# Delta rule: the layout of the keys in SBUF, component by component

**Profile.** The page is one execution under the profiler, slowest core; times in us unless marked ns, Lnnn a source line. Parts: engine busy times, 40 slices in busy tenths (PEclk is TensorE's granted clock), DMA queues, the critical chain, the costliest instruction groups (busy, mean ns, idle before and its releaser), DMA issues. The chain is left out here.

```text
span 634.1 us, 9328 instructions
## 1 busy us (share of the span) xinstructions
PE 568.5 (90%) x3423; PEld 332.7 (52%) x3425; DVE 422.2 (67%) x827; ACT 284.5 (45%) x487; POOL 315.0 (50%) x285
## 2 busy tenths in 40 slices
PE   4978889999997999999969958988999997999892
PEld 3746744444446543444327334475577776657561
DVE  5864765777837456777537894679999984346362
ACT  4124555455554345555503643776443421255251
POOL 4522318888893067888940005000899980103253
PEclk9697999999999999999988998999999997698997
DMA  7000000000000110000000000000000000091412
GB/s 182 1 1 1 1 1 1 1 0 1 1 1 0 32 33 2 2 0 1 1 0 1 1 1 0 2 0 1 1 2 1 1 0 4 7 318 53 122 39 59
DMA packets 19250, 13.84 MB, mean 22 GB/s; under 512 B 4555, under 2 KB 17685, under 8 KB 19205
## 3 DMA queue, kind: packets, MB, share of 16 engines
q1 hardware_dynamic: 16709, 10.45, 6.0%
q0 software_dynamic: 1264, 2.26, 1.3%
q10 hardware_dynamic: 1232, 0.53, 0.3%
HBM read 9.05 MB, written 4.71 MB: 22 GB/s over the span
## 5 line engine op out<-in xcount | busy, mean ns | idle before, releaser
L780 DVE TENSOR_REDUCE peaks<-bank 128x2 f32<-128x1024 f32 (+1 forms) x80 | 91.3, 1141 | 59.4 <-PE bank L927 47.5
L677 ACT ACTIVATE probs<-bank 128x1024 f32<-128x1024 f32 (+1 forms) x80 | 78.4, 1022 | 59.1 <-PE bank L967 48.9
L1094 POOL TENSOR_TENSOR prob_sums<-prob_sums,probs 128x1024 f32<-128x1024 f32 x32 | 75.7, 2366 | 6.5 <-ACT probs L677 5.0
L985 PE MATMUL bank<-probs,values 128*64 128x512 f32 (+1 forms) x320 | 78.8, 607 | 0.0
L2104 POOL TENSOR_TENSOR dr_asked<-dr_state,queries 128x512 f32<-128x512 f32 x32 | 48.9, 1528 | 49.6 <-ACT dr_state L1679 49.3
L800 DVE RECIPROCAL centered<-squared 128x256 f32<-128x256 f32 x32 | 55.0, 1735 | 21.6 <-ACT squared L689 21.6
L1091 POOL TENSOR_TENSOR prob_sums<-probs 128x1024 f32<-128x1024 f32 x16 | 38.1, 2379 | 56.0 <-ACT probs L677 56.0
L1679 ACT ACTIVATE dr_state<-bank 128x256 f32<-128x256 f32 x64 | 24.6, 384 | 47.6 <-DVE dr_padded L1805 39.3
L1974 PE MATMUL bank<-dr_xn,identity 128*128 128x256 f32 x128 | 41.4, 405 | 0.8 <-DVE dr_xn L1818 0.6
L1971 PE MATMUL bank<-dr_state,identity 128*128 128x256 f32 x128 | 38.9, 385 | 1.9 <-DVE queries L1788 1.0
L1099 POOL TENSOR_TENSOR prob_sums<-prob_sums,probs 77x1024 f32<-77x1024 f32 x16 | 37.9, 2370 | 0.3
(11 more groups left out here) (462 smaller groups left out, 1206.3 us busy)
## 6 DMA issues: line engine op xcount, KB each, us to landing
sorted_rows<-blank_rows SPq DMA_DIRECT2D x1, 1080.0 KB, 12.9
x_wkv<-in_L_xattn_Wkv SPq DMA_DIRECT2D x2, 512.0 KB, 6.2
rt_in<-in_L_ffn_rt_gate SPq DMA_DIRECT2D x1, 1024.0 KB, 6.4
rt_in<-in_L_ffn_rt_up SPq DMA_DIRECT2D x1, 1024.0 KB, 9.0
token_out<-blank_rows SPq DMA_DIRECT2D x1, 960.0 KB, 9.9
slot_rows<-sorted_rows SPq DMA_DIRECT2D x3, 288.0 KB, 3.9
x_rows<-in_x ACTq DMA_DIRECT2D x1, 512.0 KB, 4.1
x_wq<-in_L_xattn_Wq SPq DMA_DIRECT2D x1, 512.0 KB, 3.9
```

The costliest lines, as they stand in the source:

```text
L677: a(probs[0:w, n % 2, kt, :, :], bank[0:w, at:at + 2, :], ACT.Exp).then_inc(sem("probs_ready"), 1)
L780: v.tensor_reduce(target, source, AX.X, ALU.max).then_inc(sem("max_taken"), 1)
L985: ins = mm(bank[at, OUT, :], values[0:w, kt, j * P + hh * DH0:j * P + (hh + 1) * DH0], probs[0:w, n % 2, kt, hh, :], start=kt == 0, stop=k ...
L1094: s.pool(nc.gpsimd.tensor_tensor(total, total, probs[:, side, kt, :, :], ALU.add))
```

**Old kernel.**

| | before |
|---|---|
| median of 3 runs | 635.95 us (633.44 to 639.02) |
| the profiled execution: its time, its span | 636.19 us, 634.1 us |
| VectorE busy | 422.2 us, 67% |
| TensorE matmul busy | 568.5 us, 90% |
| GpSimd busy | 315.0 us, 50% |
| ScalarE busy | 284.5 us, 45% |
| mean granted TensorE clock | 0.947 |

**Computes.**

```python
q = silu(short_conv(x @ Wq.T)); k = silu(short_conv(x @ Wk.T)); v = silu(short_conv(x @ Wv.T))
beta = sigmoid(x @ Wb.T)                       # then by heads; q and k divided by their lengths
def step(S, inp):                              # S: 8 x 8 for each head and batch
    q_t, k_t, v_t, b_t = inp
    v_new = (v_t - einsum('bhd,bhdm->bhm', k_t, S)) * b_t[..., None]
    S = S + einsum('bhd,bhm->bhdm', k_t, v_new)
    o_t = einsum('bhd,bhdm->bhm', q_t, S)
    return S, o_t
S, o = scan(step, S0, (q, k, v, beta))         # over all tokens
```

**Modification.** The tile of keys changes from [partition, chunk, token, component] to [partition, component, chunk, token], the layout that the queries have. The copies that fill it write 512 neighbouring elements instead of elements 32 bytes apart. The two products in the token loop read, for each chunk, eight components that now lie 4096 bytes apart (1024 elements of 4 bytes) instead of side by side. The flat view for the later blocks keeps its size and is made in the new order.

```diff
-        keys8 = sb("keys8", [P, INST, CHUNK, DH])
+        keys8 = sb("keys8", [P, DH, INST, CHUNK])
...
-        keys_flat = keys8[:, :, :, :].rearrange("p i c d -> p (i c d)")
+        keys_flat = keys8[:, :, :, :].rearrange("p d i c -> p (d i c)")
...
-                    a(queries8[:, d, at, :] if n else keys8[:, at, :, d],
+                    a(queries8[:, d, at, :] if n else keys8[:, d, at, :],
                       bank[:, m % 4, :].rearrange("p (c s) -> p c s", s=CHUNK), ACT.Copy
...
-                        v.tensor_copy(keys8[:, b * CHUNKS:(b + 1) * CHUNKS, :, d],
+                        v.tensor_copy(keys8[:, d, b * CHUNKS:(b + 1) * CHUNKS, :],
                                       bank[:, m % 4, :].rearrange("p (c s) -> p c s", s=CHUNK)
...
                 def key(token, b):
-                    return keys8[:, halves[b], token:token + 1, :].to_broadcast(state_shape)
+                    return (keys8[:, :, halves[b], token:token + 1].rearrange("p d i o -> p i o d")
+                            .to_broadcast(state_shape))
```

**After the run.** Change in run time: +3.3%.

| | before | after |
|---|---|---|
| median (4 runs each) | 637.28 us (633.44 to 639.02) | 658.46 us (655.23 to 659.73) |
| ratio to before | | 1.0329, 95% interval 1.0291 to 1.0368 |
| span of the profiled execution | 634.1 us | 653.3 us |
| VectorE busy | 422.2 us | 440.7 us |
| a product with keys: read of the state / update, mean | 425 / 419 ns | 605 / 612 ns |

A forecast was written before the change was run, and what follows sets the result against it. The prediction took VectorE to set the token loop's pace, with almost no idle time. From 636 us it took off 2.5 us for cheaper spreading and added 25 us for stepped reads, giving 659 us, range 640 to 668.

The forecast's parts named there:

- The mechanism of the prediction: Token loop: VectorE, with almost no idle time, pays for stepped key reads; the loop gets 21.5 to 30 us longer.
- That a longer VectorE operation reaches the end: Token loop: VectorE's three state operations (456, 425, 419 ns) set the pace, so whatever one gains or loses reaches the end.
- The price of the read: Token loop: at 0.66 to 0.92 ns an element, each of 128 products reading 256 key elements is 168 to 236 ns longer.
- The loop's forecast of 21.5 to 30 us: Token loop: total lengthening from 128 products with keys, each 168 to 236 ns longer.
- the 25 us taken from the middle: Token loop: the loss entered in the sum, out of a range of 21.5 to 30 us.
- the total of 659 us: Whole kernel: 636 - 2.5 + 25 = 659 us, range 640 to 668; slower by over 1% given 0.82.
- The gain in the spreading: Spreading of keys: eight VectorE copies fall from 1164 to 692 ns, 3.8 us in all, of which 2.5 us is counted.
- the refilling of the banks: Spreading: TensorE must still refill the banks, so only 2.5 us of the 3.8 us gain is counted.
- That GpSimd only has to fit into the longer token: Token loop: GpSimd stays within the longer token; no size given.
- The way to the other side: Token loop, rival: stepped VectorE reads run full rate with the other operand from PSUM; 633.5 us, no separate chance given.
- the 375 ns of the reduce: Stepped SBUF reduce, 128 elements 32 bytes apart: step costs some 84 ns, 0.66 ns an element; the rival calls it something else.

**Why the prediction was right, and where its steps were off.**

**The main cause.** The kernel became 21.2 us slower because VectorE sets the pace of the token loop, and its two products per half and token read 256 key elements each that no longer lie side by side: they went from 425 and 419 ns to 605 and 612 ns. With the same tile, filled the same way, but read side by side, they took 425 and 420 ns again and the kernel 634.3 us, 2.4 us faster than before. The mechanism of the prediction, that VectorE pays for reading with a step and hands it on to the token, is thereby shown, and not only the sum. That the price is one for each element was not tested, as every product reads 256.

**That a longer VectorE operation reaches the end.** Right in the main. The reduce between the products, which does not read the keys, stayed at 456 to 458 ns, VectorE had no idle time to give (1.1 us before the updates, none before the reads of the state), and the stretch from the first update to the last grew by 21.9 us, from 75.5 to 97.4 us. The 128 products alone grew by 24 us (64 times 180 ns and 64 times 193 ns). Of the 0.75 us by which the four products of a token grew, 0.67 us reached the token, which went from 2.41 to 3.08 us: neighbouring instructions overlap in the records, and the starts moved apart by less than the operations grew. About 1.0 us of the 21.9 is not the step's: from 440 to 442 us the profile after has a granted TensorE clock of 0.50, the lower of its two levels, after TensorE had been busy for 1.9 of the 4 us before. VectorE there waits 0.9 us for two matmuls, and the first token takes 4.1 us. The kernel before has a clock of 1.00 throughout this part. The kernels with the read at 8 bytes and with the copies alone had such a stretch too (0.50 for 2 us, and loops 1.2 us longer than before with products as short as before), while those with 32 bytes and with GpSimd side by side had none, so it does not belong to the stepped read.

**The price of the read.** The prediction set two prices as bounds: 0.66 ns an element, from the one reduce that read with a step, and 0.92 ns, from the copies that wrote with one. The lower one fits: with GpSimd reading side by side, 161 to 171 ns on 256 elements are 0.63 to 0.67 ns. The higher one was wrong for a read: writing with a step costs VectorE 472 ns on 512 elements, and reading with one costs some 30% less per element. The loop's forecast of 21.5 to 30 us therefore came out at its lower end, 21.9 us, and the 25 us taken from the middle were the mis-sized term, 3 us too high. Even the 21.9 us is a sum of things that the forecast did not have: it holds some 2.5 us from GpSimd and 1.0 us of lower clock, and lacks the 0.08 us a token that the overlap absorbed. That the total of 659 us fell on the measured 658.5 us is luck: the predicted loss was 22.5 us and the measured one 21.2 us, and the runs of before beside it lay at 637.3 us rather than 636.

**The gain in the spreading.** It was taken as 2.5 us. The copies on VectorE fell to 687 ns (692 foretold), those on ScalarE from 1190 to 594 ns, and the stretch got 2.1 us shorter; with the copies changed alone the kernel was 2.4 us faster (0.8 to 3.9). VectorE's busy time in the copies of keys fell by 3.0 us (8.4 to 5.4 us), and its waits for TensorE's matmuls between them grew by 0.9 us (1.0 to 1.9 us), which is the refilling of the banks that the prediction allowed for. The rest of the 3.8 us, by which the eight durations fell in sum, is overlap of neighbouring records.

**That GpSimd only has to fit into the longer token.** This step missed something. GpSimd does fit: its multiply and its sum, 1566 and 736 ns, stay under a token of 3.1 us. But it also lengthens VectorE's products while it reads with a step itself. With GpSimd reading side by side they were 19 and 22 ns shorter on average, some 2.6 us over the loop. No row of the kernel before shows this, as VectorE read without a step there and its reads of the state in PSUM took 424 to 426 ns whether GpSimd's multiply was under way or not.

**The way to the other side.** The rival was that a stepped read is free when the other operand comes from PSUM, and that the 375 ns of the reduce had another reason. The first did not hold: all but two reads of the state have their other operand in PSUM and took 605 ns (425 before); the two with both operands in SBUF took 582 ns (416 before). No run changed the reduce; its price of 0.66 ns an element agrees with that of the products, which speaks for the step as its reason and does not prove it.

**What to carry to other kernels.**

Where a tile is written once and read several times (here two products read each key, and each product takes it twice), the layout belongs to the reader: the writer saved 2 us and the reader paid 22. Before an access pattern gets a step, look for any instruction in the same profile that already has one on that engine, compare it with its neighbours of the same kind without a step, and take the difference per element; one reduce of 375 ns, set against reduces of 224 and 456 ns on 64 and 288 neighbouring elements, priced each product at 168 ns more, and with GpSimd reading side by side they cost 161 to 171 ns more. A step of 8 bytes with 4-byte elements was free on VectorE, one of 16 bytes already cost all of it.

**What the runs showed of the hardware.**

- VectorE reading one float32 operand from SBUF with a step: nothing more at 8 bytes (425 ns on 256 elements), 180 ns more at 16 bytes, 186 ns at 32 bytes and 180 ns at 4096 bytes for the read of the state. The values at 8 and 16 bytes come from one run each.
- GpSimd's multiply of 512 elements takes 1566 ns with the queries at a step of 4096 bytes and 1275 ns with them side by side, 0.57 ns an element, while VectorE reads at 4096 bytes in both; with VectorE reading side by side the stepped one takes 1528 ns.
- VectorE and GpSimd slow each other when both read SBUF with a step of 4096 bytes: VectorE's products took 0.63 us on average inside GpSimd's multiply (up to 0.67) and 0.59 us outside it, and GpSimd's multiply took 1566 ns on average instead of 1528. With GpSimd reading side by side, VectorE's longest read of the state was 608 ns. Why they do is not settled by these runs; with VectorE's step at 16 or 32 bytes GpSimd's multiply kept 1531 to 1534 ns.
